# Casting 152 instead of 118 expert weight chunks in DRAM ahead of the expert stage

**Trace summary.** How to read it: one execution, slowest core, us unless ns; L and a number is a source line. 1 busy time by engine, 2 the same in 40 slices (tenths; PEclk the granted TensorE clock), 3 DMA queues, 4 the chain that set the end, 5 groups by cost and what they waited for, 6 DMA issues and landing times.

```text
span 2719.2 us, 45362 instructions; the slowest of 8 cores (2695.2 to 2719.2 us)
## 1 busy us (share of the span) xinstructions
PE 2518.3 (93%) x16814; PEld 1573.7 (58%) x16814; DVE 726.9 (27%) x1472; ACT 534.8 (20%) x899; POOL 486.3 (18%) x762
## 2 busy tenths in 40 slices
PE   5999989899999999999899999999898797979998
PEld 2444434344544444444487788778786686866443
DVE  2542657573443211111000011111110000000765
ACT  0010445443453000000011111111111110110211
POOL 1000545440001011111121212111121121211100
PEclk9999989899999999999999999999999898989999
DMA  9979989587777855668999999999999999999753
GB/s 155 172 120 109 139 133 125 105 171 197 217 203 153 148 132 124 159 145 122 181 199 200 199 199 197 198 194 200 197 198 313 215 204 206 203 201 218 252 185 117
DMA packets 153935, 483.15 MB, mean 178 GB/s; under 512 B 17056, under 2 KB 70688, under 8 KB 144800
## 3 DMA queue, kind: packets, MB, share of 16 engines
q0 software_dynamic: 78080, 346.63, 71.8%
q1 hardware_dynamic: 75648, 133.63, 15.6%
HBM read 670.77 MB, written 135.56 MB: 297 GB/s over the span
## 4 chain that ended last, share of the span: by engine, by line
PE 61%; DMA 32%; SPq 3%; issue 1%; DVE 1%; ACT 1%; another core or an unknown queue 1%; POOL 0%; DVEq 0%; ACTq 0%; POOLq 0%
DMA ch<-pc_s 20%; PE pb L649 15%; PE pb L555 14%; PE pb L497 7%; PE pb L710 7%; PE pb L454 5%; DMA o_s<-ost 4%; PE pb L388 4%; PE pb L390 4%; SPq L1446 3%; DMA y_s<-yst 3%; DMA dw<-sd 2%; DMA xw<-xw 1%; DMA hs_s<-hsg 1%; PE pbh L570 1%
## 5 line engine op out<-in xcount | busy, mean ns | idle before, releaser
L649 PE MATMUL pb<-ch,xsT 128*128 x5888 | 693.4, 276 | 59.9 <-DMA ch<-eg 35.9
L649 PEld LDWEIGHTS pb<-ch,xsT 128*128 128x128 bf16 x5888 | 569.1, 99 | 163.2 <-issue 93.4
L555 PE MATMUL pb<-x1T,sgw 128*128 128x512 bf16 x2048 | 450.4, 379 | 2.0 <-DVE hsg L868 1.4
L649 PE MATMUL pb<-ch,hT 128*128 x2944 | 345.6, 281 | 59.4 <-ACT yst L1153 32.7
L649 PEld LDWEIGHTS pb<-ch,hT 128*128 128x128 bf16 x2944 | 293.2, 101 | 111.2 <-issue 69.2
L555 PEld LDWEIGHTS pb<-x1T,sgw 128*128 128x128 bf16 x2048 | 198.1, 98 | 231.9 <-issue 2.6
L983 DVE TENSOR_TENSOR hb<-sge,pb 128x256 bf16<-128x256 f32 x192 | 76.8, 410 | 681.6 <-ACT sge L1135 679.3
L454 PE MATMUL pb<-xT,wq 128*128 128x512 bf16 x1024 | 236.4, 385 | 0.0
L497 PE MATMUL pb<-wo,o_t 128*128 128x512 bf16 x992 | 223.4, 381 | 3.4 <-DMA wo<-wo 3.2
L1311 POOL DMA_DIRECT2D ch<-eg x192 | 101.5, 530 | 581.0 <-PE pb L649 521.7
L710 PE MATMUL pb<-dw,hsb 128*128 128x512 bf16 x896 | 193.6, 379 | 0.0
(11 more groups left out here) (145 smaller groups left out, 2025.0 us busy)
## 6 DMA issues: line engine op xcount, KB each, us to landing
ch<-eg POOLq DMA_DIRECT2D x192, 512.0 KB, 32.3
ch<-pc_s POOLq DMA_DIRECT2D x118, 512.0 KB, 32.9
ch<-ed POOLq DMA_DIRECT2D x74, 512.0 KB, 20.7
pc_s<-eg POOLq DMA_DIRECT2D x64, 512.0 KB, 15.0
pc_s<-ed POOLq DMA_DIRECT2D x54, 512.0 KB, 11.4
xres<-xt SPq DMA_DIRECT2D x16, 1024.0 KB, 6.5
out<-outb SPq DMA_DIRECT2D x16, 1024.0 KB, 5.5
y_s<-yst SPq DMA_DIRECT2D x88, 128.0 KB, 23.8
```

Of the source, the lines that this page charges most:

```text
L555: m = t.matmul(pb[2 * r + m2][:, :], sgw[(2 * f + m2) % 6][:, dc * 128:(dc + 1) * 128], x1T[tb][:, dc * 512:(dc + 1) * 512], start=dc == 0 ...
L649: m = t.matmul(pb[i // 2][:, o:o + 256], lhs(w, k), cols(w, c), start=k == 0 and i % 2 == 0, stop=k == 15, skip_group_check=True)
```

**Starting point.**

| | before |
|---|---|
| time, median of 3 runs | 2744.66 us (2739.58 to 2812.08) |
| profiled execution, its own time | 2720.73 us |
| its span, slowest core | 2719.2 us |
| TensorE matmul busy | 2518.3 us (93%) |
| weight loads of TensorE busy | 1573.7 us (58%) |
| VectorE / ScalarE / GpSimd busy | 726.9 / 534.8 / 486.3 us |
| moved by the core's DMA engines | 483.15 MB, mean 178 GB/s |
| HBM read / written | 670.77 / 135.56 MB |
| casts into `pc_s` | 118 of 512 KB |

**Task.**

```python
# x: (4, 4096, 2048) float32
x = _layernorm(x + attn(x, wq, wk, wv, wo))        # 16 query heads, 4 kv heads of 128
# feed-forward; x is now 16384 tokens x 2048
logits = x @ router_w
expert_idx = argmax(logits); score = sigmoid(max(logits))
xs = x * score[:, None]
for e in range(8):                                  # each token: its one expert
    m = (expert_idx == e)[:, None]
    xe = where(m, xs, 0.0)
    h = silu(xe @ gate_w[e]) * (xe @ up_w[e])       # gate_w, up_w: (8, 2048, 2048)
    out = out + where(m, h @ down_w[e], 0.0)        # down_w: (8, 2048, 2048)
shared = silu(x @ shared_gate_w) * (x @ shared_up_w) @ shared_down_w
x = _layernorm(x + out + shared)
```

**Modification.**

`PCK` names five chunks in place of four in each of the first 16 `j`, and eight in place of five in each of the last six: 152 in place of 118. The casts are issued at other points: in attention 28 at listed steps instead of 36, in the output projection two a tile from the second tile on (30) instead of one from the third on (14), in the shared gate and up product five a block (65) instead of three (39). The 20 in the keys' and values' stage and the 8 after the output projection stay.

```diff
-PCK = [(3, 7, 11, 15)] * 16 + [tuple(range(16)), tuple(range(1, 16, 2))] + [(1, 4, 7, 10, 13)] * 6
+PCK = ([(3, 6, 9, 12, 15)] * 16 + [tuple(range(16)), tuple(range(1, 16, 2))]
+       + [(1, 3, 5, 7, 9, 11, 13, 15)] * 6)
 PCL = [(j, k) for j in range(24) for k in PCK[j]]
 NPC = len(PCL)
+QPC = [4, 5, 6, 8, 9, 10, 11] + [s for s in range(16, 28) if s % 4 != 3] + [s for s in range(32, 47) if s % 4 != 3]
...
                 if b % 4 == 3 and gq < 2:
                     h2 = h + 8
                     g.dma_start(wq[h2 % 8][:, :], wq_d.ap()[h2, :, :]).then_inc(s_wq[h2 % 8], 16)
-                precast((s < 48) * (s % 2 + (s % 4 == 0)))
+                precast(int(s in QPC))
...
         for i in range(16):
             g.wait_ge(dv_pr, 4 * i + 4)
-            precast(int(2 <= i))
+            precast(2 * int(1 <= i))
...
             for w in (2 * (f - 3), 2 * (f - 3) + 1):
                 if w < NW:
                     gather(w)
-            precast(3)
+            precast(5)
         precast(NPC)
```

**Effect.** Change in run time: +2.3%.

The changed kernel is slower: the ratio of its time to that of the kernel before is 1.0227, with a 95% interval of 1.0169 to 1.0285. Its undisturbed executions took 2801.78 and 2806.97 us, those of the kernel before 2739.58 and 2744.66 us, so the loss is about 62 us. It is clear of zero; whether it is over 2% the interval leaves open. (The ratio leaves out executions in which one half of the chip ran at a lower clock; the plain median of all four, 2871.55 us, holds two of them.) The profiled execution is the one of 2801.78 us.

The account below looks back on a forecast made before the run. Transfers, not products, were taken to set the pace in the experts' stage. Experts -40, late loads +4 and attention -2 summed to -38 us, giving 2706 us, range 2682 to 2732.

Parts of the forecast that it names:

- The DMA engines are full in the experts' stage, and every chunk cast ahead saves 1.5 us there.: Experts' stage: transfers set the pace; 16 more ready chunks save 24 us in gate and up, 18 more 27 in down.
- About 40 us less in the experts.: Experts' stage: of 51 us saved, about 40 count, since small-row stores and TensorE's own time take part of the rest.
- A cast costs 3.1 us of DMA, and the idle share of the engines has room for it; late loads cost 4 us in all.: Output projection and shared stage: casts of about 3.1 us fit beside DMA shares 0.72 and 0.62; late loads charged 4 us.
- the 0.62: Shared stage: DMA share read as leaving room, to rise to about 0.83 with five casts a block instead of three.
- Eight casts fewer in attention give back 2 us.: Attention: issuing eight fewer casts there shortens the kernel by 2 us.
- The way to the other side.: Output projection and shared stage: casts crowd loads, 16 tiles each stall some 3 us; experts gain at most 20; about 2770.

Follow-up runs that it names:

- second profile: The kernel before, with no edit, profiled once more: 2768.66 us.

**Why the prediction was wrong.**

The prediction forecast 2706 us (2682 to 2732) where the kernel before takes 2742 us; the change takes about 2804 us. The main cause of the measured outcome is this: a cast from DRAM to DRAM uses HBM bandwidth that a core shares with its neighbour, and five casts a block of the shared stage ask for more than there is. A block takes TensorE 29.4 us; with five casts it moves 11.5 MB, which would be 392 GB/s a core, and in mid-stage it got 315. The shared stage went from 466 to 555 us. With that part alone put back the stage took 466 us and the kernel 2739.1 us; with only two unused casts a block added to the kernel before, the shared stage took 551 us; and with those on four of the eight cores, two neighbours that both had them took 555 and 548 us, cores whose neighbour had none took 514 and 510 us, and an untouched pair took 465.5 us. Two loads into SBUF in place of the two casts, 2.1 MB over HBM instead of 3.1, made a block 33.1 us long where the casts made it 36.6. (Unless said otherwise, figures of the kernel before are those of its second profile; the prediction had read the first, a quick execution.)

Step by step:

- *The DMA engines are full in the experts' stage, and every chunk cast ahead saves 1.5 us there.* Right, and well sized. With the same shared stage ahead, five ready chunks a slice in place of four shortened a slice from 47.45 to 45.90 us and gate and up from 788.5 to 762.8 us, 25.7 us where 24 were forecast.
- *About 40 us less in the experts.* Right in sum. Gate and up became 16.8 us and down 21.6 us shorter than in the second profile of the kernel before, 38.4 us together. The gate and up gain lost some 9 us again to the five casts a block ahead of it: with these and only four ready chunks a slice, this part took 788.5 us instead of 779.6, and 6 of the 9 us lie in its first slice. There the first chunk, issued behind casts in one queue, landed 52 to 56 us after its issue in the changed kernel, and 31 to 37 us after it in the second profile of the kernel before.
- *A cast costs 3.1 us of DMA, and the idle share of the engines has room for it; late loads cost 4 us in all.* This is the step that failed. The output projection lost 33 us and the shared stage 89, together 122 us, 2.9 us for each of the 42 casts added there. Three things were wrong in it. First, a float32 load's price was put on a cast: the load moves 1.05 MB over HBM, the cast 1.57, an estimated 5.0 us at 315 GB/s. Second, the room was read from the share of time in which engines were busy. That share is no measure of what HBM has left: in the changed shared stage it rose from 0.62 to 0.99 with only 143 instead of 138 GB/s written, some 10% more over HBM, because each packet took longer. On one core a cast packet took 2.86 us in the first profile before and 4.38 us after. Third, the 0.62 was that of a quick execution, and the lowest of its eight cores (0.62 to 0.80); a second profile of the same kernel has 0.83 to 0.92 in this place, and on the same core cast packets of 4.57 us, with no time lost.
- *What bytes would have said.* The block before moves 8.4 MB in 29.4 us, 285 GB/s of the 325 that the experts' stage reaches: room for 1.2 MB a block, less than one cast, and the change added two. An output projection tile moves 2.6 MB of its own and, with two casts, 5.8 MB, which at 325 GB/s is 17.7 us in place of its 15.1; measured were 18.1 us a tile, the mean from the sixth to the fifteenth. Both could have been had from the profile before, whose 46.6 us slices move 15.4 MB, 331 GB/s.
- *Eight casts fewer in attention give back 2 us.* Under-sized: attention became 34.4 us shorter. A cast packet there took 4.3 to 4.5 us before (from 300 to 550 us), so eight such casts, 16 packets on 16 engines each, are about 35 us of DMA time, by estimate. On one core TensorE waited 28.0 us there for the running state (`kvb`); after, it did not wait for this at all, and its largest wait there was 1.2 us. The stores of attention's results (`o_s<-ost`), 4% of the chain that ended last before, are no longer among its main lines. The number and the places of these casts changed together, and neither was tried alone, so how the 34 us split is open.
- *The way to the other side.* The way to a slower kernel was named: late loads in both stages, 3 us for each of 16 tiles, and experts that gain no more than 20 us, together 2770 us. The late loads are what happened, but the experts gained 38 us. The 3 us a tile were right for the output projection in mid-stage (18.1 us in place of 15.1, 33 us in all), and nothing stood there for the shared stage, where 13 blocks grew by 6.8 us each. The chance given to a loss of over 2% was 0.03.

How a stall for the weights (`sgw`) costs more than its wait is seen in the shared stage of the changed kernel. The lines below are one such stall on its slowest core: the start in us, the length, and in brackets the idle time before and what ended it.

```profile
1284.44 0.61 PE L572 MATMUL pbh<-ident_sb,gx 128*128 128x128 bf16 x8
1290.25 4.42 PE L557 MATMUL pb<-x1T,sgw 128*128 128x512 bf16 x10 [5.20 <-DMA sgw<-sg]
```

and the same place by stretches. The columns are the stretch and its length, the busy time (and number of instructions) of TensorE, its weight loads, VectorE, ScalarE and GpSimd, then the granted clock, the DMA share and GB/s:

```profile
1280.00:1290.00 10.00, 5.05 (x30) 2.39 (x28) 1.29 (x2) 0.60 (x1) 4.19 (x8) 0.95 0.94 123
1290.00:1295.00 5.00, 4.53 (x11) 1.71 (x13) 0.00 (x0) 0.00 (x0) 0.42 (x1) 0.50 1.03 157
1295.00:1300.00 5.00, 5.00 (x21) 2.00 (x20) 0.00 (x0) 0.60 (x1) 0.00 (x0) 0.91 1.36 193
1300.00:1305.00 5.00, 4.90 (x29) 2.50 (x30) 1.33 (x2) 0.60 (x1) 0.00 (x0) 1.00 1.04 134
```

After 5.20 us without work the granted clock is 0.50, the lower of its two levels (1.2 GHz), and 11 matmuls are done in 5 us where the next 5 us hold 21; then the clock is back at 1.00. So the waits of 59.3 us for `sgw` are less than the 89 us that the stage lost.

**What to carry to other kernels.**

Before moving transfers into a stage that looks idle, add up the bytes that the stage reads from and writes to HBM, casts between DRAM buffers with both sides, and set their rate beside the highest that another stage of the same kernel reaches; here 325 GB/s a core in the experts' stage with all eight running, and 315 in the stage that was overfilled. The busy share of DMA engines does not tell the room: packets stretch when a neighbour is at work (2.65 and 4.59 us for the same program), and the share differs between executions (0.62 to 0.80 and 0.83 to 0.92). Profile twice before resting a sum on it. A cast ahead moves 1.57 MB now to save 0.52 MB later, so it only pays where the bytes are truly spare.

**What the runs showed of the hardware beyond that.**

A core's DMA packets go with when its neighbour starts. In kernels with three casts a block on both cores of a pair, the mean cast packet between 1050 and 1250 us goes with how far apart the two entered the shared stage, counted within one block of 29.1 us (times are each core's own, so the offset is approximate):

```
offset, us     cast packet of the two cores, us
 0.6           4.57, 4.38    kernel before, 2nd profile, cores 6 and 7
 0.8           4.64, 4.49    same, cores 4 and 5
 3.7           3.85, 4.26    same, cores 0 and 1
 4.0           4.26, 3.58    same, cores 2 and 3
 4.8           4.25, 3.59    shared stage put back, cores 6 and 7
 5.4           2.92, 3.82    kernel before, 1st profile, cores 4 and 5
 6.3           2.50, 3.46    shared stage put back, cores 2 and 3
 9.4           2.51, 3.05    shared stage put back, cores 4 and 5
10.1           2.98, 2.73    kernel before, 1st profile, cores 2 and 3
10.8           2.65, 2.86    unused casts on four cores, cores 6 and 7
11.6           2.86, 2.75    kernel before, 1st profile, cores 6 and 7
12.0           2.65, 2.82    same, cores 0 and 1
13.8           2.63, 2.66    shared stage put back, cores 0 and 1
```

Cores whose bursts of casts fall together have packets as long as in a full stage, and cores whose bursts alternate have short ones, with TensorE's pace unchanged: the shared stage took 465.5 to 468 us in all of these. This was seen across runs and not set by an edit, so it is a pattern that fits the shared memory and no proof of its own. It would explain why the first profile showed so much more room than the second.
